# Reordering TensorE's groups within a slot of an attention kernel: scores and values adjacent, transposes between the two halves of the jobs

### Which function is being tuned?

```python
q = (x @ w_q).reshape(b, nh, seg_len, d)          # 128 x 16 heads x 64 x 64
k = (h @ w_k).reshape(b, nh, total, d)            # total = 128
v = (h @ w_v).reshape(b, nh, total, d)
r = (R[-total:] @ w_r).reshape(1, nh, total, d)
ac = einsum('bhid,bhjd->bhij', q + u1, k)
bd = einsum('bhid,bhjd->bhij', q + u2, r)[:, :, i_idx, (j_idx - i_idx + seg_len - 1) % total]
s = where(causal, ac + bd, 0.0) / d ** 0.5
p = softmax(where(s == 0.0, -inf, s)) * att_mask[:, None, :, None]
y = (p @ v).reshape(b, seg_len, nh * d) @ mlp_w + x
out = (y - mean(y)) / sqrt(var(y) + 1e-5) * ln_gamma + ln_beta
```

### What does the change do?

Outside the last block, TensorE's slot goes from scores, transposes, half the jobs, values, half the jobs to scores, values, half the jobs, transposes, half the jobs. ScalarE follows: its slot goes from a third of the jobs, `probT`, a third, `att`, a third, exponentials to `att`, half the jobs, `probT`, half the jobs, exponentials. The lags of the groups, the buffers and the instructions stay as they are.

```diff
@@ ScalarE, block_program
-                    copy_jobs(n, slots, portion(jobs, 0, 3))
+                    early = slots is not LAST
+                    if early and stage(n, i, LAG_V):
+                        results(*stage(n, i, LAG_V))
+                    copy_jobs(n, slots, portion(jobs, 0, 2 if early else 3))
                     if stage(n, i, LAG_T):
                         transposed_probabilities(*stage(n, i, LAG_T))
-                    copy_jobs(n, slots, portion(jobs, 1, 3))
-                    if stage(n, i, LAG_V):
+                    copy_jobs(n, slots, portion(jobs, 1, 2 if early else 3))
+                    if not early and stage(n, i, LAG_V):
                         results(*stage(n, i, LAG_V))
-                    if slots is not LAST:
-                        copy_jobs(n, slots, portion(jobs, 2, 3))
                     if stage(n, i, 0):
                         exponentials(*stage(n, i, 0))
-                    if slots is LAST:
+                    if not early:
                         copy_jobs(n, slots, portion(jobs, 2, 3))
@@ TensorE, block_program
                     if stage(n, i, 0) and (slots is not LAST or i == FIRST):
                         scores(*stage(n, i, 0))
+                    if slots is not LAST:
+                        if stage(n, i, LAG_V):
+                            values(*stage(n, i, LAG_V))
+                        do_jobs(n, slots, portion(jobs, 0, 2))
+                        if stage(n, i, LAG_T):
+                            transposes(*stage(n, i, LAG_T))
+                        do_jobs(n, slots, portion(jobs, 1, 2))
+                        continue
                     if stage(n, i, LAG_T):
                         transposes(*stage(n, i, LAG_T))
 
-                    if slots is LAST and i + 1 == HP // GP:
+                    if i + 1 == HP // GP:
                         pe.wait_ge(job_act, act_before(n))
                         pe.wait_ge(job_dve, dve_before(n))
-                    if slots is LAST and stage(n, i + 1, 0):
+                    if stage(n, i + 1, 0):
                         scores(*stage(n, i + 1, 0))
                     do_jobs(n, slots, portion(jobs, 0, 2))
                     if stage(n, i, LAG_V):
                         values(*stage(n, i, LAG_V))
                     do_jobs(n, slots, portion(jobs, 1, 2))
-                    if slots is LAST:
-                        part_step(n, slots, i)
+                    part_step(n, slots, i)
```

### What did one profiled run look like?

The page is one execution under the profiler, slowest core; times in us unless marked ns, Lnnn a source line. Parts: engine busy times, 40 slices in busy tenths (PEclk is TensorE's granted clock), DMA queues, the critical chain, the costliest instruction groups (busy, mean ns, idle before and its releaser), DMA issues.

```text
span 215.9 us, 6890 instructions; the slowest of 8 cores (212.0 to 215.9 us)
## 1 busy us (share of the span) xinstructions
PE 192.6 (89%) x2720; PEld 159.8 (74%) x2720; DVE 143.7 (67%) x263; ACT 123.7 (57%) x413; POOL 58.0 (27%) x112
## 2 busy tenths in 40 slices
PE   7669999999697999999998999999999867998850
PEld 6558888966586887788867887778888756787740
DVE  1135677973689989848758497557837889963425
ACT  2226832032356879876623367998736589988400
POOL 2004092000002522402222020452221275546201
PEclk9757999999699999999999999999999999999995
DMA  4999099857977848497999465698597479974101
GB/s 119 200 269 172 13 356 345 190 169 201 321 222 200 157 106 196 148 303 214 227 308 274 126 196 142 193 287 250 139 193 119 99 183 217 183 157 101 55 3 49
DMA packets 64876, 39.95 MB, mean 185 GB/s; under 512 B 36284, under 2 KB 55244, under 8 KB 64844
## 3 DMA queue, kind: packets, MB, share of 16 engines
q1 hardware_dynamic: 64844, 39.51, 69.9%
HBM read 22.19 MB, written 17.30 MB: 183 GB/s over the span
## 4 chain that ended last, share of the span: by engine, by line
PE 70%; issue 8%; DMA 7%; ACT 5%; DVE 3%; POOL 2%; SPq 2%; POOLq 1%; DVEq 0%
PE psum L845 15%; PE psum L846 12%; PE psum L847 12%; PE psum L973 7%; PE psum L986 6%; PE psum L998 6%; PE psum L875 6%; ACT prob L614 4%; DMA kT<-in_w_q 4%; PE psum L920 4%; DMA pos_dram<-pos_out 3%; PE psum L913 1%; POOL prob L529 1%; PE psum L1054 1%; ACT probT L595 1%
## 5 line engine op out<-in xcount | busy, mean ns | idle before, releaser
L614 ACT ACTIVATE prob<-prob,shift 128x128 f32<-128x128 f32 x128 | 49.7, 396 | 4.1 <-POOL shift L536 4.1
L726 DVE TENSOR_SCALAR qT<-psum,u1s 128x512 f32<-128x512 f32 x32 | 34.8, 1120 | 10.1 <-PE psum L847 10.0
L586 ACT ACTIVATE kT<-psum 128x512 f32<-128x512 f32 x32 | 19.1, 596 | 28.0 <-PE psum L847 27.3
L529 POOL TENSOR_TENSOR prob<-prob,weight 128x512 f32<-128x512 f32 x32 | 33.3, 1040 | 2.5
L524 POOL TENSOR_TENSOR weight<-inverse,mask_i 128x4 f32<-128x4 f32 x32 | 6.4, 199 | 90.9 <-DVE inverse L792 90.8
L775 DVE TENSOR_TENSOR prob<-psum,pos_in 128x512 f32<-128x512 f32 x32 | 22.0, 687 | 11.5 <-PE psum L973 8.7
L710 DVE TENSOR_TENSOR pos_out<-psum,u2r 128x320 f32<-128x320 f32 (+3 forms) x32 | 18.7, 589 | 14.1 <-PE psum L847 9.8
L583 ACT ACTIVATE val_out<-psum 128x512 f32<-128x512 f32 x24 | 14.3, 596 | 20.2 <-PE psum L847 13.8
L986 PE MATMUL psum<-ident,prob 128*128 128x128 f32 x128 | 20.9, 285 | 4.7 <-ACT probT L595 2.7
L614 ACT ACTIVATION_READ_ACCUMULATOR prob<-prob,shift 128x1 f32 x128 | 25.0, 195 | 0.0
L973 PEld LDWEIGHTS psum<-kT,qT 64*64 64x64 f32 x1024 | 18.2, 137 | 8.3 <-issue 5.4
(11 more groups left out here) (93 smaller groups left out, 348.8 us busy)
## 6 DMA issues: line engine op xcount, KB each, us to landing
pos_dram<-pos_out SPq DMA_DIRECT2D x32, 256.0 KB, 2.4
val_dram<-val_out SPq DMA_DIRECT2D x32, 256.0 KB, 3.9
pos_in<-pos_dram SPq DMA_DIRECT2D x64, 128.0 KB, 3.8
val_in<-val_dram SPq DMA_DIRECT2D x64, 128.0 KB, 3.6
h_tok<-in_h SPq DMA_DIRECT2D x2, 512.0 KB, 7.2
mlp<-in_mlp_w SPq DMA_DIRECT2D x2, 512.0 KB, 14.0
x_tok<-in_x SPq DMA_DIRECT2D x2, 256.0 KB, 3.5
att<-in_w_r SPq DMA_DIRECT2D x1, 512.0 KB, 5.5
```

The source lines that it names most:

```text
L529: nc.gpsimd.tensor_tensor(p, p, weight[:, g % 4, :].unsqueeze(2).to_broadcast([128, GP, TOT]), ALU.mult).then_inc(prob_done, 1)
L614: last_exp = nc.scalar.activation(e, e, ACT.Exp, bias=shift[:, g % 4, p:p + 1], scale=EXP_SCALE, accum_out=total[:, g % 4, p:p + 1])
L726: last = nc.vector.tensor_scalar(query_cols(g, c), ps.rearrange("k (q s b) -> k q s b", q=2, s=XR), SHRINK, u1s[:, n + 1:n + 2], ALU.mult, ...
```

### How long did it take before?

| | before |
|---|---|
| time, median of 3 runs (range) | 222.65 us (219.46 to 234.39) |
| time of the profiled execution | 217.71 us |
| span of its slowest core | 215.9 us (8 cores: 212.0 to 215.9) |
| TensorE matmul busy | 192.6 us (89%) |
| TensorE weight loads busy | 159.8 us (74%) |
| VectorE busy | 143.7 us (67%) |
| ScalarE busy | 123.7 us (57%) |
| GpSimd busy | 58.0 us (27%) |
| chain that ended last | TensorE 70%, issue 8%, DMA 7%, ScalarE 5%, VectorE 3% |
| of it: scores L973, transposes L986, values L998 | 7%, 6%, 6% |
| of it: store of position terms (DMA pos_dram<-pos_out) | 3%, one piece of 7.30 us from 105.85 us |

### Did it help?

New time over old: 1.0185, so slower.

| | before | after |
|---|---|---|
| time, median of 20 runs (range) | 220.63 us (217.07 to 235.09) | 223.35 us (220.75 to 225.87) |
| ratio after to before, 95% interval | | 1.0185 (1.0145 to 1.0225) |
| span of the slowest core of the profiled execution (8 cores) | 215.9 us (212.0 to 215.9) | 221.5 us (212.3 to 221.5) |

The kernel became slower by 1.85%. In some executions the cores of one die run slower whatever the kernel, so ratios are taken over the other executions alone, are not the quotient of the medians, and are left out where too few are left.

The account below looks back on a forecast made before the run. TensorE was taken to bound the kernel (busy all of 10.00 us late in the body). Savings of 1.6 to 3.4 us plus perhaps 1 us, partly given back, left 1 to 4 us net: from about 221 to 218.5 us, range 214.5 to 222.5.

Parts of the forecast that it names:

- The saving of 0.09 to 0.19 us a slot: TensorE's slots: scores and values share one small-tile visit, saving 0.09 us if scores to values costs as before, 0.19 if free.
- the case for which the forecast had 0.09 us: TensorE's slot: scores to values costs as much as scores to transposes did, so 0.09 us a slot is saved.
- a cheaper entry: From products into small tiles: values started 0.32 us after the last product, against 0.23 between products, 0.09 us more.
- The 0.10 us on leaving: After the values, the second product starts 0.33 us after the first, read as 0.10 us more on leaving small tiles.
- The sum over the slots: TensorE's saving a slot, taken over 18 slots, gives 1.6 to 3.4 us.
- jobs ahead of the first transposes: Prologue's end: first transposes wait for GpSimd, and jobs placed ahead of them hide perhaps 1 us more.
- the way to end slower: Values wait for ScalarE's copy of the transposes: 0.4 us in each of 18 slots, 7.2 us less the gain, near 226.
- a store of position terms would absorb part of the time won: A 7.30 us store of position terms on the chain partly absorbs time won ahead of it; 1 to 4 us net.
- ScalarE would take some of it back: Slots with two value products keep ScalarE as busy as TensorE, so part of the gain is given back; no separate size.

### Why was the prediction wrong?

The change puts TensorE's values next to its scores at the start of a slot, and the transposes between the two halves of the jobs. The forecast was a gain of 1 to 4 us, to 218.5 us (214.5 to 222.5); the kernel took 223.35 us, 1.0185 times the time before.

**Main cause.** The values of a slot now come about half a slot earlier, but the loads of their operand `val_in` from DRAM are issued where they were. Near the turn from one head to the next, where the next head's values are stored and the DMA engines are full (share 0.96 to 1.01), a load took up to 5.9 us to land. In slot 18 of the body, at that turn, the time from the load's issue to its use fell on one core from 6.8 to 4.3 us; the load's second half landed at 145.50 us, and the values started at 145.59, where they were due at 143.25. With the new order in the body alone TensorE waited 0.8 to 2.6 us there, on each of the eight cores of one execution. With the loads of the body's own groups issued one slot earlier, and nothing else moved, that slot took 4.73 us on every core instead of 6.64 us on the mean (8.56 us at worst), and the time went from 1.0185 to 0.9998 (0.9953 to 1.0044) of the time before. That is about 1.9%, 4.1 us of 220.6 us: as much as the whole net loss. The two ratios come from different sets of runs; in one set, run side by side, the medians were 223.01 and 219.38 us, 3.6 us apart. With the old order in the prologue the same move of loads was worth less, 0.8% (0.9975 to 0.9894 within one set). That the wait is for the load is shown; its price by these runs is 0.8 to 1.9%.

**Second cause.** The first values of the first head, at the end of the prologue, wait for their load too, 0.3 to 2.5 us on most cores; there the load can't move ahead of the stores whose data it reads, and on the slowest core the values started 0.14 us after it had landed. Slots 19 and 20, near the end of the prologue, went from 8.70 to 9.16 us on the mean and 11.53 us at worst. With the old order put back in the prologue and the body's loads early, the ratio was 0.9894 (0.9849 to 0.9939) against 0.9998 with the new order in the prologue as well, in another set: about 1.0%. Alone, with the old order in the body, it cost 0.4% (ratio 1.0044, 0.9999 to 1.009). Taken off the changed kernel one after the other, the terms are 1.9% for the body's wait, 1.0% for the prologue's, and a gain of 1.1% that is left; these sizes hold across sets and in this order only, as both waits cost less where the other was absent.

**Why a wait costs more than itself.** After 2.26 us without work TensorE ran for 3.8 us at a granted clock of 0.55, so a slot that waited 2.3 us grew by 3.7 us. Not every wait brought that: in slot 18 with the new order in the body alone, a wait of 1.4 us made a slot of 6.17 us and one of 2.6 us a slot of 7.38 us, close to 4.73 us plus the wait. The Trainium skill, "TensorE: Matmul & The Clock Gate", section "Part 1: The HAM clock gate", says that the throttled clock is the default and that activity releases it; the trace agrees, with 0.55 after the wait and 1.00 later. And the time is that of the slowest core: in the profiled execution it was one that waited in the prologue and in slot 18 (2.09 and 2.24 us).

**The steps of the forecast, one by one.**
- The saving of 0.09 to 0.19 us a slot was right in size: 0.14 us in a slot of two value products, 3.41 to 3.27 us. The working was right in part. Scores to values costs as much as scores to transposes did (0.62 and 0.63 us), the case for which the forecast had 0.09 us, from a cheaper entry; the other 0.05 us, which it did not have, came from shorter transposes among the products. The 0.10 us on leaving, which it read as a price of the small tiles, was not to be had: the product behind the transposes pays nearly as much (0.31 us to the next one instead of 0.23). The Trainium skill, "TensorEngine Tiling (Array Packing)", Key Properties, says that changing the tiling mode drains TensorE; that scores of 64x64 and values of 128x64 hand over no more cheaply is in keeping with it, though no run here shows the drain by itself.
- The sum over the slots, 1.6 to 3.4 us for 18 of them, fits where no wait covers it: with the new order in the sixteen slots of the body alone and its loads early the kernel took 216.28 us against 218.74 us.
- That jobs ahead of the first transposes, at the prologue's end, hide about 1 us was half right. The prologue's slots 19 and 20 shrank by 0.71 us (8.70 to 7.99) on the cores that did not wait, and the new wait took more than that back.
- The step that failed is the account of what the values wait for. The forecast counted one of their two operands, ScalarE's copy of the transposed probabilities, named as the way to end slower, at 226 us. In slot 18 that copy was done 0.14 us before the values were due, and TensorE still stood idle for 2.26 us, for the other operand, which the forecast does not mention. That operand comes by DMA and cost nothing before the change, as it landed just in time: 0.1 to 1.1 us ahead of the values of slot 18 on the eight cores. The change takes these values 2.03 us forward within the slot, so a wait there could have been read from the trace of before.
- That a store of position terms would absorb part of the time won fits the traces. In the body's slots 10 to 13, where TensorE waits for that store's buffers, the mean of the cores was 30.32 us before and 30.39 and 30.00 us in two executions after, though on the cores that waited least it fell from 29.36 to 28.58 us. That ScalarE would take some of it back in slots with two value products did not show: there the slots kept their full 0.14 us, and ScalarE had been busy for 9.21 of 10.00 us, not as busy as TensorE. But absorbing a gain can't make a kernel slower; the loss came from a load that the forecast left out.

**What stays open.** The parts measured one at a time (0.9975 and 1.0066 for the new order in the body alone in two sets, 1.0044 for the prologue alone) add up to less than 1.0185 by the first set and to about 1.011 by the second; why the sum falls short was not settled. The length of the waits varies between executions. So do the body's slots 10 to 13, where TensorE waits for the position terms' buffers: they took 28.6 to 35.2 us on single cores, 34.56 us on one core of the changed kernel after a stop of 3.08 us, and no run took this wait away. The last block of the changed kernel was longer by 0.6 us in its profiled execution (23.25 after 22.64 us), but not in a second one (22.64 us).

### What carries over to other kernels?

When an instruction moves ahead in its engine's order, list every operand it reads, and take for each the margin from its arrival to its use in the trace; an operand that shows no wait may arrive just in time (0.1 to 1.1 us ahead here), and a DMA's margin must be held against its landing time in the busiest stretch, not its median (5.9 against 3.8 us here). Move the load with its consumer. A wait on TensorE can cost more than its length when the clock falls behind it (3.7 us for 2.3 us here), and on eight cores the worst core's wait is the one that counts.

### What was not expected of the hardware?

Loads of 128 KB took from 2.5 to 5.9 us to land within the same 30 us of one core, as the DMA engines' share rose to 1.01. After stops of TensorE of 2.09 and 2.26 us, on two cores and in two places, the granted clock was 0.61 and 0.55 in the following 4 us; in the same execution it stayed at 1.00 after stops of 2.24 and 2.51 us on other slots or cores. So the length of the stop alone does not tell whether the clock falls.
